# Bias loads in three line ranges with a semaphore each, and new orders of work on every engine

## What was changed

- The rows of a pair's bias are cut at `LOW` = 1024 and `TOP` = 2816 of 3808 elements. The first half of the queries' unit (f = 0) reads from `LOW` to the end, the second (f = 1) from 0 to `TOP`.
- Each range has its own semaphore: `bias_in` for [LOW, ROW) of pairs 0 and 1 and for [LOW, TOP) of pairs 2 and 3, `bias_top` for [TOP, ROW) of pairs 2 and 3, `bias_low` for [0, LOW) of all.
- SyncE starts the load of the top range of pairs 2 and 3 when unit 2p - 4 has added its bias, and that of the other two when unit 2p - 3 has. Of pairs 0 and 1 the upper part is loaded ahead of the low one.
- All bias loads are SyncE's now; before, ScalarE waited for the table to be written and started half of the loads of pair 0.
- The four lists of steps are ordered anew. Their steps are the same.

```diff
+LOW, TOP = (HT // 2 * PITCH, (HT + HT // 2 - RT) * PITCH)
...
 PE_ORDER = order("""
-    qkh0.0 qkh1.0 qkh0.1 qk0.0 qk1.0 qk0.1 m0.0 m0.1 m0.2 m0.3 v0 m0.4 m0.5 m0.6 m0.7 v1 ct0 m1.0 m1.1 v2 s0.0 s0.1
-    s0.2 s0.3 m1.2 qkh1.1 m1.3 qk1.1 v3 m1.4 s0.4 m1.5 pv0.0 m1.6 m1.7 pv0.2 s0.5 pv0.1 ct1 s0.6 m2.0 qkh0.2 m2.1
...
-    rb0 m3.5 s2.3 qkh1.3 m3.6 qk1.3 pv1.7 pv2.0 m3.7 s2.4 m4.0 pv2.2 ct3 m4.1 m4.2 s2.5 pv2.1 s2.6 pv2.3 s2.7 m4.3
...
-    s3.7 pv3.3 m5.1 pv3.5 m5.2 s4.0 s4.1 pv3.4 s4.2 s4.3 pv3.6 s4.4 pv3.7 m5.3 pv4.0 gsum0 m5.4 m5.5 pv4.2 m5.6 s4.5
+    qkh0.0 qkh1.0 qk0.0 qk1.0 qkh0.1 m0.0 qk0.1 qkh1.1 qk1.1 m0.1 v0 m0.2 m0.3 m0.4 m0.5 m0.6 m0.7 v1 ct0 m1.0 m1.1
+    m1.2 v2 s0.0 s0.1 m1.3 s0.2 m1.4 s0.3 v3 m1.5 s0.4 m1.6 pv0.0 m1.7 s0.5 pv0.2 ct1 m2.0 pv0.1 m2.1 s0.6 m2.2
...
+    qkh0.3 m3.7 qk0.3 qkh1.3 qk1.3 ct3 s2.3 pv1.7 pv2.0 m4.0 s2.4 s2.5 pv2.2 m4.1 m4.2 s2.6 pv2.1 m4.3 pv2.3 s2.7
...
+    gsum0 m5.7 pv4.1 s4.6 ct5 s4.7 m6.0 pv4.3 m6.1 m6.2 pv4.5 m6.3 pv4.4 m6.4 pv4.6 rb2 s5.0 s5.1 s5.2 m6.5 pv4.7
...
 DVE_ORDER = order("""
...
-    m4.3 m4.4 s3.0 s3.2 m4.5 s3.3 m4.6 m4.7 ot1 s3.5 m5.0 rb1 s3.6 s3.7 ot2 m5.1 m5.2 s4.0 s4.2 s4.3 rsum0 m5.3
-    gsum0 m5.4 m5.5 m5.6 s4.5 s4.6 m5.7 rb2 s4.7 m6.0 m6.1 m6.2 ot3 s5.0 s5.2 m6.3 s5.3 m6.4 m6.5 m6.6 m6.7 s5.5
...
+    m5.6 rsum0 s4.5 gsum0 m5.7 s4.6 s4.7 m6.0 m6.1 m6.2 m6.3 m6.4 rb2 s5.0 s5.2 m6.5 m6.6 m6.7 s5.3 ot3 s5.5 m7.0
...
-    bias_in = [sem(f"bias_in{p}") for p in range(PAIRS)]
+    bias_in, bias_top, bias_low = ([sem(f"bias_{n}{p}") for p in range(PAIRS)] for n in ("in", "top", "low"))
...
+    def bias_there(eng, u):
+
+        p, f = unit(u)
+        if f == 1:
+            eng.wait_ge(bias_low[p], 16 * RT)
+            return
+        eng.wait_ge(bias_in[p], 16 * RT)
+        if p > 1:
+            eng.wait_ge(bias_top[p], 16 * RT)
...
-    def load_bias(eng, p, parts):
+    def load_bias(eng, p, first, end, done):
 
-        for r in parts:
-            src = bass.AP(tab.tensor, tab.offset + 2 * p * PTS + r * PITCH, [[1, WD], [PTS, 2], [1, ROW]])
-            eng.dma_start(bias[r * WD:(r + 1) * WD, p % 2, :, :], src).then_inc(bias_in[p], 16)
+        for r in range(RT):
+            src = bass.AP(tab.tensor, tab.offset + 2 * p * PTS + r * PITCH + first, [[1, WD], [PTS, 2], [1, end - first]])
+            eng.dma_start(bias[r * WD:(r + 1) * WD, p % 2, :, first:end], src).then_inc(done, 16)
...
-            load_bias(sp, 0, range(RT // 2))
-            load_bias(sp, 1, range(RT))
+            load_bias(sp, 0, LOW, ROW, bias_in[0])
+            load_bias(sp, 0, 0, LOW, bias_low[0])
+            load_bias(sp, 1, LOW, ROW, bias_in[1])
+            load_bias(sp, 1, 0, LOW, bias_low[1])
...
-        def next_bias(p):
-
-            u = 2 * p - 3
+        def added(u):
             for j in range(NT):
                 if (u, j) not in POOLED:
                     read(sp, ("s", u, j))
             sp.wait_ge(S["pool_added"], sum(at <= (u, NT - 1) for at in POOLED))
-            load_bias(sp, p, range(RT))
+
+        def next_top(p):
+
+            added(2 * p - 4)
+            load_bias(sp, p, TOP, ROW, bias_top[p])
+
+        def next_bias(p):
+
+            added(2 * p - 3)
+            load_bias(sp, p, LOW, TOP, bias_in[p])
+            load_bias(sp, p, 0, LOW, bias_low[p])
...
         swap_heads(1)
+        next_top(2)
         swap_heads(2)
         next_bias(2)
         swap_heads(3)
         load_weights(0)
+        next_top(3)
         next_bias(3)
...
-            pool.wait_ge(bias_in[u // 2], 16 * RT)
+            bias_there(pool, u)
...
-        act.wait_ge(S["tab_out"], 16 * RT)
-        load_bias(act, 0, range(RT // 2, RT))
...
-            if f == 0 and n == 0:
-                dve.wait_ge(bias_in[p], 16 * RT)
+            if n == 0:
+                bias_there(dve, u)
```

More of the change, by code:

```diff
@@ L84 @@
 PE_ORDER = order("""
-    qkh0.0 qkh1.0 qkh0.1 qk0.0 qk1.0 qk0.1 m0.0 m0.1 m0.2 m0.3 v0 m0.4 m0.5 m0.6 m0.7 v1 ct0 m1.0 m1.1 v2 s0.0 s0.1
-    s0.2 s0.3 m1.2 qkh1.1 m1.3 qk1.1 v3 m1.4 s0.4 m1.5 pv0.0 m1.6 m1.7 pv0.2 s0.5 pv0.1 ct1 s0.6 m2.0 qkh0.2 m2.1
-    qk0.2 s0.7 pv0.3 pv0.5 s1.0 m2.2 pv0.4 s1.1 s1.2 m2.3 m2.4 pv0.6 s1.3 qkh1.2 m2.5 qk1.2 pv0.7 s1.4 pv1.0 m2.6
-    m2.7 s1.5 pv1.2 m3.0 pv1.1 s1.6 ct2 pv1.3 s1.7 m3.1 qkh0.3 m3.2 qk0.3 pv1.5 s2.0 pv1.4 m3.3 s2.1 s2.2 pv1.6 m3.4
-    rb0 m3.5 s2.3 qkh1.3 m3.6 qk1.3 pv1.7 pv2.0 m3.7 s2.4 m4.0 pv2.2 ct3 m4.1 m4.2 s2.5 pv2.1 s2.6 pv2.3 s2.7 m4.3
@@ L90 @@
-    pv2.5 m4.4 pv2.4 s3.0 s3.1 s3.2 pv2.6 m4.5 s3.3 pv2.7 s3.4 m4.6 pv3.0 m4.7 s3.5 pv3.2 m5.0 rb1 pv3.1 ct4 s3.6
-    s3.7 pv3.3 m5.1 pv3.5 m5.2 s4.0 s4.1 pv3.4 s4.2 s4.3 pv3.6 s4.4 pv3.7 m5.3 pv4.0 gsum0 m5.4 m5.5 pv4.2 m5.6 s4.5
-    pv4.1 s4.6 pv4.3 m5.7 rb2 s4.7 ct5 pv4.5 m6.0 m6.1 pv4.4 m6.2 pv4.6 s5.0 s5.1 s5.2 m6.3 pv4.7 s5.3 lot0 m6.4
-    pv5.0 m6.5 lot1 m6.6 pv5.2 s5.4 m6.7 s5.5 lot2 pv5.1 m7.0 ct6 m7.1 pv5.3 lot3 rb3 lot4 s5.6 s5.7 pv5.5 m7.2 m7.3
-    pv5.4 lot5 m7.4 pv5.6 s6.0 s6.1 s6.2 s6.3 s6.4 pv5.7 m7.5 pv6.0 pv6.2 gsum1 s6.5 m7.6 rb4 pv6.1 m7.7 pv6.3 s6.6
@@ L95 @@
[L95 to L98, removed]
-DVE_ORDER = order("""
-    qk0.0 qk1.0 m0.0 qk0.1 m0.1 m0.2 m0.3 v0 m0.4 m0.5 m0.6 m0.7 v1 m1.0 m1.1 v2 s0.0 s0.2 s0.3 m1.2 m1.3 qk1.1 v3
-    m1.4 m1.5 m1.6 m1.7 s0.5 s0.6 m2.0 m2.1 qk0.2 s0.7 s1.0 m2.2 s1.2 m2.3 m2.4 s1.3 m2.5 qk1.2 m2.6 m2.7 s1.5 m3.0
-    s1.6 s1.7 m3.1 m3.2 qk0.3 s2.0 m3.3 s2.2 ot0 m3.4 rb0 m3.5 m3.6 s2.3 qk1.3 m3.7 m4.0 m4.1 s2.5 m4.2 s2.6 s2.7
-    m4.3 m4.4 s3.0 s3.2 m4.5 s3.3 m4.6 m4.7 ot1 s3.5 m5.0 rb1 s3.6 s3.7 ot2 m5.1 m5.2 s4.0 s4.2 s4.3 rsum0 m5.3
-    gsum0 m5.4 m5.5 m5.6 s4.5 s4.6 m5.7 rb2 s4.7 m6.0 m6.1 m6.2 ot3 s5.0 s5.2 m6.3 s5.3 m6.4 m6.5 m6.6 m6.7 s5.5
[L106 to L111, removed]
@@ L113 @@
-ACT_ORDER = order("""
[L114 to L124, removed]
@@ new lines @@
+    qkh0.0 qkh1.0 qk0.0 qk1.0 qkh0.1 m0.0 qk0.1 qkh1.1 qk1.1 m0.1 v0 m0.2 m0.3 m0.4 m0.5 m0.6 m0.7 v1 ct0 m1.0 m1.1
+    m1.2 v2 s0.0 s0.1 m1.3 s0.2 m1.4 s0.3 v3 m1.5 s0.4 m1.6 pv0.0 m1.7 s0.5 pv0.2 ct1 m2.0 pv0.1 m2.1 s0.6 m2.2
+    pv0.3 s0.7 pv0.5 m2.3 s1.0 qkh0.2 m2.4 qk0.2 qkh1.2 qk1.2 pv0.4 s1.1 m2.5 pv0.6 s1.2 s1.3 pv0.7 m2.6 s1.4 m2.7
+    pv1.0 m3.0 pv1.2 ct2 m3.1 pv1.1 s1.5 s1.6 s1.7 m3.2 pv1.3 s2.0 m3.3 pv1.5 pv1.4 m3.4 s2.1 m3.5 pv1.6 s2.2 m3.6
+    qkh0.3 m3.7 qk0.3 qkh1.3 qk1.3 ct3 s2.3 pv1.7 pv2.0 m4.0 s2.4 s2.5 pv2.2 m4.1 m4.2 s2.6 pv2.1 m4.3 pv2.3 s2.7
@@ new lines @@
+    s3.0 pv2.5 m4.4 pv2.4 s3.1 m4.5 rb0 s3.2 m4.6 pv2.6 m4.7 s3.3 pv2.7 s3.4 m5.0 pv3.0 m5.1 s3.5 ct4 pv3.2 m5.2
+    pv3.1 s3.6 s3.7 m5.3 pv3.3 rb1 m5.4 pv3.5 s4.0 pv3.4 m5.5 s4.1 s4.2 pv3.6 s4.3 pv3.7 m5.6 s4.4 pv4.0 s4.5 pv4.2
+    gsum0 m5.7 pv4.1 s4.6 ct5 s4.7 m6.0 pv4.3 m6.1 m6.2 pv4.5 m6.3 pv4.4 m6.4 pv4.6 rb2 s5.0 s5.1 s5.2 m6.5 pv4.7
+    m6.6 pv5.0 m6.7 s5.3 s5.4 pv5.2 s5.5 ct6 m7.0 pv5.1 lot0 m7.1 pv5.3 m7.2 rb3 s5.6 lot1 m7.3 pv5.5 s5.7 lot2 m7.4
+    pv5.4 m7.5 s6.0 s6.1 pv5.6 lot3 s6.2 lot4 s6.3 pv5.7 m7.6 lot5 s6.4 pv6.0 pv6.2 gsum1 s6.5 m7.7 rb4 pv6.1 pv6.3
@@ new lines @@
+    ct7 s6.6 s6.7 pv6.5 rb5 pv6.4 pv6.6 s7.0 s7.1 s7.2 s7.3 pv6.7 lot6 s7.4 lot7 pv7.0 pa0.0 s7.5 pa1.0 rb6 pv7.2
+    pv7.1 pa2.0 pb0.0 pb1.0 lot8 pb2.0 s7.6 pa0.1 s7.7 mean1.0 pv7.3 pv7.5 pv7.4 lot9 pv7.6 pv7.7 var1.0 ot7 lot10
+    lot11 rstd1.0 rb7 pa1.1 pa2.1 pb0.1 pb1.1 pb2.1 fa0.0 fa1.0 mean1.1 fa2.0 fa3.0 fa4.0 fa5.0 var1.1 fa6.0 fa7.0
+    rstd1.1 fa8.0 fa9.0 fa10.0 fa11.0 fa0.1 fa1.1 fa2.1 fa3.1 fa4.1 fa5.1 fa6.1 fa7.1 fa8.1 fa9.1 fa10.1 fa11.1""")
+DVE_ORDER = order("""
+    qk0.0 qk1.0 m0.0 qk0.1 m0.1 qk1.1 v0 m0.2 m0.3 m0.4 m0.5 m0.6 m0.7 v1 m1.0 m1.1 m1.2 v2 s0.0 m1.3 s0.2 m1.4 s0.3
+    v3 m1.5 m1.6 m1.7 s0.5 m2.0 m2.1 m2.2 s0.6 s0.7 m2.3 s1.0 qk0.2 m2.4 qk1.2 m2.5 s1.2 s1.3 m2.6 m2.7 m3.0 m3.1
+    s1.5 s1.6 s1.7 m3.2 s2.0 m3.3 m3.4 m3.5 ot0 s2.2 m3.6 m3.7 qk0.3 qk1.3 s2.3 m4.0 s2.5 m4.1 m4.2 s2.6 m4.3 s2.7
+    s3.0 m4.4 m4.5 rb0 s3.2 m4.6 m4.7 s3.3 m5.0 m5.1 s3.5 ot1 m5.2 s3.6 s3.7 m5.3 m5.4 rb1 s4.0 m5.5 s4.2 s4.3 ot2
+    m5.6 rsum0 s4.5 gsum0 m5.7 s4.6 s4.7 m6.0 m6.1 m6.2 m6.3 m6.4 rb2 s5.0 s5.2 m6.5 m6.6 m6.7 s5.3 ot3 s5.5 m7.0
+    m7.1 m7.2 rb3 s5.6 m7.3 s5.7 m7.4 m7.5 s6.0 s6.2 s6.3 ot4 m7.6 rsum1 gsum1 s6.5 m7.7 rb4 ot5 s6.6 s6.7 split rb5
+    s7.0 s7.2 s7.3 pa0.0 ot6 s7.5 rb6 pa1.0 pa2.0 pb0.0 pb1.0 pb2.0 s7.6 xs1.0 s7.7 centre1.0.0 centre1.0.1 pa0.1
+    centre1.0.2 sq1.0 rstd1.0 ot7 norm1.0.0 norm1.0.1 rb7 norm1.0.2 rest1.0.1 pa1.1 rest1.0.2 pa2.1 pb0.1 pb1.1
+    pb2.1 xs1.1 fa0.0 centre1.1.0 centre1.1.1 centre1.1.2 fa1.0 fa2.0 sq1.1 fa3.0 rstd1.1 fa4.0 norm1.1.0 norm1.1.1
+    norm1.1.2 rest1.1.1 rest1.1.2 fa5.0 fa6.0 fa7.0 fa8.0 fa9.0 fa10.0 fa11.0 fa0.1 fa1.1 fa2.1 fa3.1 fa4.1 fa5.1
+    fa6.1 fa7.1 fa8.1 fa9.1 fa10.1 fa11.1""")
@@ new lines @@
+ACT_ORDER = order("""
+    qk0.0 qk1.0 qk0.1 qk1.1 ct0 s0.1 e0.0 e0.2 s0.4 e0.1 e0.3 ct1 e0.5 e0.4 e0.6 qk0.2 e1.0 qk1.2 s1.1 e0.7 e1.1
+    e1.2 s1.4 e1.3 ct2 e1.5 sums0 e1.4 e1.6 s2.1 e1.7 e2.0 e2.2 qk0.3 qk1.3 ct3 s2.4 e2.1 e2.3 e2.5 sums1 e2.4 e2.6
```

(13 more changed lines are left out.)

## The computation

```python
tokens = _ln_c(x).reshape(b, c, n).transpose(0, 2, 1)
qkv = (tokens @ qkv_w + qkv_b).reshape(b, n, 3, NUM_HEADS, HEAD_DIM)
q, k, v = ...
attn = jnp.einsum('bhnd,bhmd->bhnm', q * scale, k)
attn = attn + _relative_bias(h, w, mlp_w1, mlp_b1, mlp_w2, mlp_b2)[None]
attn = jax.nn.softmax(attn, axis=-1)
out = jnp.einsum('bhnm,bhmd->bhnd', attn, v)
x = x + (out @ proj_w + proj_b)
t = to_tokens(x)
t = t + bitlinear(gelu(bitlinear(_ln_t(t), W1, b1)), W2, b2)
```

## The kernel as it stood

| what | value |
|---|---|
| device time, median of 3 | 360.32 us (358.94 to 361.5) |
| profiled execution, its own time | 359.84 us |
| profiled execution, span of the slowest core (core 3) | 357.7 us |
| spans of the 8 cores | 352.6 to 357.7 us |
| TensorE (PE) busy | 308.8 us, 86% |
| VectorE (DVE) busy | 274.7 us, 77% |
| ScalarE (ACT) busy | 195.4 us, 55% |
| GpSimd (POOL) busy | 105.0 us, 29% |
| DMA moved | 27.69 MB |
| chain that ended last, by engine | PE 57%, DVE 14%, ACT 9%, DMA 7%, issue 5%, POOL 4% |

### One profiled run, no edit

The page is one execution under the profiler, slowest core; times in us unless marked ns, Lnnn a source line. Parts: engine busy times, 40 slices in busy tenths (PEclk is TensorE's granted clock), DMA queues, the critical chain, the costliest instruction groups (busy, mean ns, idle before and its releaser), DMA issues.

```text
span 357.7 us, 4579 instructions; the slowest of 8 cores (352.6 to 357.7 us)
## 1 busy us (share of the span) xinstructions
PE 308.8 (86%) x1720; PEld 126.2 (35%) x1720; DVE 274.7 (77%) x405; ACT 195.4 (55%) x254; POOL 105.0 (29%) x96
## 2 busy tenths in 40 slices
PE   0758878999999997999799998789999999999960
PEld 0326323442332331232122332134355554544450
DVE  6997686679788777988979789654828776589957
ACT  3755420063555473667768777886552565597030
POOL 6806520022022022188702888165002010000001
PEclk9986986899999999999799999999989999999995
DMA  5929999001002796808943700000000000000004
GB/s 161 235 59 230 235 201 167 2 0 44 3 0 45 154 203 128 266 1 155 199 84 110 223 2 1 2 0 2 0 0 2 0 2 0 1 3 0 0 2 176
DMA packets 12902, 27.69 MB, mean 77 GB/s; under 512 B 7056, under 2 KB 9488, under 8 KB 11856
## 3 DMA queue, kind: packets, MB, share of 16 engines
q1 hardware_dynamic: 10432, 25.14, 30.1%
q10 hardware_dynamic: 2448, 2.26, 2.9%
HBM read 24.47 MB, written 1.70 MB: 73 GB/s over the span
## 4 chain that ended last, share of the span: by engine, by line
PE 57%; DVE 14%; ACT 9%; DMA 7%; issue 5%; POOL 4%; ACTq 2%; SPq 1%; DVEq 0%; POOLq 0%
PE acc L721 10%; PE ring L816 9%; PE ring L788 9%; PE ring L704 7%; PE ring L649 6%; DMA bias<-tab 6%; PE ring L768 5%; PE ring L669 5%; POOL xn L559 3%; ACT xn L943 3%; PE ring L687 3%; ACT zp L905 2%; DVE qk L385 2%; DVE ring L1092 2%; DVE prod L1132 1%
## 5 line engine op out<-in xcount | busy, mean ns | idle before, releaser
L1092 DVE CUSTOM_DVE_ANT_1 ring<-ring,bias 128x1024 f32<-128x1024 f32 x64 | 77.6, 1239 | 9.1 <-PE ring L687 6.5
L905 ACT ACTIVATE zp<-zp 128x1024 f32<-128x1024 f32 x64 | 66.1, 1050 | 22.6 <-issue 10.3
L721 PE MATMUL acc<-zp,v 128*64 128x512 f32 x256 | 69.9, 629 | 3.6 <-ACT zp L905 3.6
L583 POOL TENSOR_TENSOR zp<-zp,bias 128x1024 f32<-128x1024 f32 x16 | 37.8, 2364 | 107.9 <-ACT zp L898 107.9
L1099 DVE TENSOR_TENSOR zp<-ring,bias 128x1024 f32<-128x1024 f32 x48 | 57.9, 1220 | 10.1 <-PE ring L704 9.1
L704 PE MATMUL ring<-qk 64*128 64x512 f16 x384 | 50.8, 382 | 1.0 <-DVE qk L1069 0.4
L649 PE MATMUL ring<-xn,room 128*128 128x512 f16 x144 | 33.5, 380 | 1.5 <-DVE xn L376 1.1
L687 PE MATMUL ring<-qk 64*128 64x512 f16 x96 | 26.9, 400 | 8.1 <-DVE cm L1092 3.4
L788 PE MATMUL ring<-xn,room 128*128 128x512 f16 x144 | 31.7, 379 | 0.0
L704 PEld LDWEIGHTS ring<-qk 64*128 64x128 f16 x384 | 15.9, 95 | 37.5 <-issue 13.4
L898 ACT ACTIVATE zp<-ring 128x1024 f32<-128x1024 f32 x16 | 16.4, 1023 | 17.3 <-PE ring L704 15.7
(11 more groups left out here) (151 smaller groups left out, 457.9 us busy)
## 6 DMA issues: line engine op xcount, KB each, us to landing
bias<-tab SPq DMA_DIRECT2D x14, 952.0 KB, 17.7
room<-L_ffn_W SPq DMA_DIRECT2D x2, 2304.0 KB, 10.4
bias<-tab ACTq DMA_DIRECT2D x2, 952.0 KB, 14.6
room<-L_conv_qkv_w SPq DMA_DIRECT2D x1, 1728.0 KB, 10.3
t<-x SPq DMA_DIRECT2D x3, 512.0 KB, 6.4
out<-t SPq DMA_DIRECT2D x5, 256.0 KB, 2.2
qk<-L_conv_proj_w SPq DMA_DIRECT2D x2, 288.0 KB, 4.4
xo<-qk SPq DMA_DIRECT2D x4, 128.0 KB, 2.3
```

Source lines behind the costliest of these rows:

```text
L583: nc.gpsimd.tensor_tensor(scores, scores, score_bias(u, j), ALU.add).then_inc(S["pool_added"], 1)
L721: last = nc.tensor.matmul(acc[SEAT * hh:SEAT * (hh + 1), f, :], v[:, j, 2 * p + hh, :], zp[:, (u * NT + j) % Z, hh, :], start=first, stop= ...
L905: nc.scalar.activation(probs(u, j), probs(u, j), ACT.Exp, scale=SCALE).then_inc(S["p_ready"], 1)
L1092: nc.vector.tensor_tensor_reduce(out=image(buf[:, :]), in0=image(buf[:, :]), in1=max_bias(u, hh, i), scale=1.0, scalar=-3.0e38, op0=ALU.ad ...
```

## Measured

New time over old: 0.984, so faster.

| | before | after |
|---|---|---|
| device time, median of 5 | 360.26 us | 353.96 us |
| ratio | | 0.984 (0.980 to 0.988) |
| profiled execution, span of the slowest core | 357.7 us (core 3) | 350.7 us (core 5) |
| PE, DVE, ACT, POOL busy | 308.8, 274.7, 195.4, 105.0 us | 301.4, 273.9, 194.2, 105.9 us |
| first row maximum on VectorE, mean of 8 cores | 49.0 us | 46.0 us |

The kernel became 6.3 us faster by the medians, 1.6% by the ratio. One of the 5 executions of the changed kernel (375.46 us) was in a slow state of the chip, with a lower granted clock on four cores, and the ratio leaves it out. All of the gain is made before the first layer: from there to the second layer both kernels take 38.0 us.

What follows compares the result with a forecast made beforehand. TensorE was taken to bound the attention, so only its waits and the slow clock behind them could be won back: 2.3 us, 2.5 us and 0.5 us, together 5.3 us; 360.3 - 5.3 = 355.0 us, range 350.5 to 359.8 us.

Steps and rivals of the forecast that it cites:

- The bias wait of 2.3 us: VectorE's first maximum of unit 4 waits for pair 2's bias; loading the top range a unit earlier gains 2.3 us.
- all of it on the chain: At the first maximum of unit 4, the whole 2.3 us of removed bias wait shortens the kernel.
- The start of the attention: At the first maxima, reordered projections win back 2.5 us of 5.7 us of TensorE stall and slow clock.
- The group sum: TensorE's 1.64 us wait and 2.5 us of slow clock; moved three maxima later, still close behind its source: 0.5 us gained.
- The strongest case against the forecast: In units 4 to 6 late VectorE stalls TensorE, outweighing the gain by 7 us: 367 us; slower by over 1%: 0.08.

Runs made afterwards that it cites:

- lists cut in unit 4: The changed kernel with the lists of before from the first group sum, in the middle of unit 4, on: 359.69 us, ratio 1.001.

## Review

### Why the prediction came near, and which of its steps failed

Forecast were 355.0 us, with 350.5 to 359.8 as range, by three gains that add up to 5.3 us. Measured were 353.96 us against 360.26, a gain of 6.3 us. The total fits; the sum behind it does not. Two terms were too large, one was too small, and two gains had no term at all, so that the near hit is in good part luck.

**The main cause of the outcome** is that the two parts of the change work together and not one by one. The new loads alone took 360.8 us, the new lists alone 365.8 us, both together 354.0 us, against 359.5 to 360.3 us before. The new lists ask for the bias of the next pair earlier. With whole loads, and the copy of the row sums kept ahead of them, VectorE stood 6.8 to 10.0 us for the bias of pairs 2 and 3 and the kernel took 362.8 us; with the loads in three ranges, and the copy also ahead, it never stood for bias and the kernel took 351.1 us. About 1.1 us of those 11.7 us belong to an earlier start. The new loads alone gain nothing, and their trace shows a new wait: the old lists copy the row sums of unit 1 while the loads of pair 3 are in flight, and VectorE stands 3.2 to 5.6 us for them. No run took that wait away while the old lists stayed.

The terms are judged below by TensorE's lag. That is the time at which TensorE reaches a place in its list, less the priced steps ahead of that place; it holds idle time and slow clock together, and is an estimate, as a mean of 8 cores. The places are the transpositions of the row maxima, ct0 to ct7, one in each unit (a head pair and half of the queries), and the first layer. The traces of single cores are those of the slowest, core 3 before and core 5 after.

**The bias wait of 2.3 us** was predicted to go, and all of it to be gained. It went: the first maximum of unit 4 runs at 134.3 us without a wait. The 2.3 us were those of the slowest core; the mean of 8 cores was 1.7 us, and that much was won from ct3 to ct4. But VectorE got a new wait, 3.4 us on core 5 and 1.0 to 3.7 us on six more. It is for a transfer of 2 KB, which took 9.8 us since the bias loads followed it by 0.2 us. From ct2 to ct3, where it stands, 1.4 us were lost. From ct1 to ct4 the lag grew by 2.0 us before and by 1.3 us after, a gain of 0.7 us. With the copy ahead of the loads that stretch adds 0.2 us (43.9 to 44.1 us) and the kernel takes 351.1 us. The step that failed is "all of it on the chain": it asked what the wait cost, and not what the earlier transfer would collide with.

**The start of the attention** was to give 2.5 us, by filling TensorE's idle and slow stretch from 50 to 58 us. The first maximum came 3.0 us earlier, and the stall of 2.32 us went. The term was still wrong, since the slow stretch did not go but moved. From 50 to 58 us the granted clock rose from 0.60 and 0.55 of full speed to 1.00 and 0.96. But from 54.5 us on TensorE stood nearly 0.6 us ahead of each of several tiles, and the clock was 0.50 from 58 to 62 us and 0.69 from 62 to 66 us. From 40 to 70 us the slow clock cost 2.4 us before and 3.2 us after (half the length of the slow stretches, mean of 8 cores). Of an early gain of 2.2 us at the maxima of unit 0, 1.1 us are left at ct1. That is the time by which the layer norm ends earlier, measured from the same step on VectorE to the spreading of the deviations on TensorE (11.6 us before, 10.5 us after, means of 8 cores). It comes from ScalarE no longer waiting for the table, which the prediction's sum left out. The list's own part is near zero.

**The group sum** was to give 0.5 us. Its wait of 1.64 us is gone, but TensorE now stands 1.41 us for the last maximum of unit 5, 4 us behind it. The slow clock is what went: on core 3 it was 0.50 from 175 to 180 us, and no core of the changed kernel has a slow stretch there. From ct4 to ct6, the stretch that holds the group sum, the lag grew by 5.9 us before and by 3.0 us after: 2.9 us. TensorE's idle time fell there from 4.9 to 3.6 us, and the cost of the slow clock from 1.5 us to nothing. So the 0.5 was too small; no run moved the group sum alone, and its own share of the 2.9 us is not shown.

On the clock the Trainium skill says, in "TensorE: Matmul & The Clock Gate", section "What's actually happening", that the array runs at 1.2 GHz after it idled and at 2.4 GHz once it is kept busy. The trace of core 3 agrees: 0.50, which is 1.2 GHz, stands behind a stall of 1.64 us in the kernel before, and 1.00 where that stall is gone. But a stall of that length is no sure sign of a slow stretch: all 8 cores had it, and on cores 1 and 5 the clock stayed at 1.00 from 170 to 180 us. The prediction took its 2.5 us of slow clock from the core on which it was longest.

**Units 6 and 7 and the output projection** had no term in the sum. The lag from ct6 to the first layer grew by 7.2 us before and 4.8 us after, 2.4 us. In the other kernels it grew by 6.4 to 6.5 us with old late lists (loads alone; lists cut in unit 4) and by 3.9 to 5.1 us with new ones. So up to 0.8 of the 2.4 us is not due to the lists, which were the same in the kernels with 7.2 and with 6.4 us. With the new lists from unit 6 on behind old ones the kernel took 359.1 us, 1.7 us less than with old lists throughout; with old lists from there on behind new ones it took 358.9 us, 5.0 us more than with new ones throughout, in part by a stall where the two lists meet. So a gain there is shown and its size is not; which of the moves in it makes it was not tried.

1.1 + 0.7 + 2.9 + 2.4 = 7.1 us of lag, against 6.3 us of device time. The strongest case against the forecast, new stalls of VectorE that outweigh the gain, is what the lists do by themselves. With the old loads they lost 6.3 us, but by waits for transfers and not because VectorE was full: 10.25 us for the row sums on core 7 (2.8 to 11.1 us on the 8 cores), and 1.9 to 4.8 us for bias.

### What to carry to other kernels

When a large load is started earlier, look for every small copy that is now in flight with it and is soon needed; here holding the loads back until a copy of row sums had landed gained another 2.8 us. Judge a new order of work and new transfers together, as each can lose alone what they win together. Measure progress as time minus the work already done, not as busy share or clock in fixed windows: a slow stretch that has left a window may stand in the next one. Read a wait on all cores before it becomes a term of a sum, as the slowest core shows the longest. A list cut in two and joined to another can have stalls at the seam, so its time is a bound and not a price.

### What the hardware showed that was not expected

The row sums of a unit are copied by two transfers of 2 KB, 0.6 us apart, from ScalarE's queue. Such a transfer lands in 2.0 us in the middle (the median of 14 before), and those of unit 0 in the kernel before, started 7.1 and 6.5 us ahead of the bias loads, took 2.0 to 2.2 us. In the changed kernel 8 bias loads (1,792 KB of the middle range and 1,024 KB of the low one, by the sizes on the page) followed from SyncE's queue. The transfer started 0.8 us ahead of them took 2.7 us on core 5 (2.7 to 6.9 us on the 8 cores), and the one started 0.2 us ahead took 9.8 us (6.0 to 10.2 us). As far ahead of four whole loads the two took 2.6 and 16.6 us, and 3.7 and 4.3 us behind the start of pair 3's loads 9.3 and 10.7 us. That the late one was started first, and by another engine, did not save it. The Trainium skill, "DMA: Bandwidth & Descriptors", section "Issuing engines are not separate DMA queues", says that DMAs of all issuing engines run on the same 16 DMA engines and interleave. The traces agree: the small transfer moves with the load that surrounds it, 9.8 us against at most 3.5 us on every core once the loads were held back.
